# Rolling the middle turns of an attention stage into a two-turn loop

## What was changed

The turns b = 2 to 13 become a loop of six passes, each with an even and an odd turn; b = 14 is written out behind it. Inside the loop `b` is a register, so wait values and DRAM addresses that contain it are computed on registers at run time. Which buffer a turn uses stays a constant of the body. It holds for all five engines.

```diff
                 turn(0, 0, FIRST)
                 turn(1, 1, SECOND)
-                for b in range(2, B - 1):
-                    turn(b, b % 2, MIDDLE)
+                with eng.Fori(2, B - 3, 2) as b:
+                    turn(b, 0, MIDDLE)
+                    turn(b + 1, 1, MIDDLE)
+                turn(B - 2, 0, MIDDLE)
                 turn(B - 1, 1, LAST)
                 turn(B, 0, AFTER)
```

## What the kernel has to compute

```python
# attention: q, k, v projections, 16 heads of 32, softmax over 77 keys
scores = einsum('bhnd,bhmd->bhnm', q, k) * scale
o = einsum('bhnm,bhmd->bhnd', softmax(scores), v)
x = x + tanh(g_xattn) * (o @ Wo.T + bo)            # q from layernorm(x)
# feed-forward, 512 -> 2048 -> 512
hidden = layernorm(x) @ W1 + b1
imag = w_imag * sin(theta + hidden * 0.1)
q = hidden + (cos(theta) * w_real + sin(theta) * w_imag) * imag * 0.1
x = x + tanh(g_ffn) * (relu(q) @ W2 + b2)
```

## The kernel as it stood

| | |
|---|---|
| time, median of 3 | 2243.6 us (2242.31 to 2246.98) |
| the profiled execution's own time | 2246.98 us |
| its span in the trace | 2245.2 us |
| mean granted TensorE clock | 0.996 |
| TensorE matmul busy | 2208.3 us, 98% |
| VectorE, ScalarE, GpSimd busy | 1401.9, 1207.8, 405.8 us |
| instructions | 31076 |
| instruction fetch queues (q8, q14) | 46 packets, 0.75 MB and 46 packets, 0.38 MB |

### One profiled run, no edit

One profiled execution on the slowest core, in us unless ns is written; L12 is line 12 of the kernel. 1 busy time (PEld: TensorE's weight loads), 2 busy tenths in 40 slices (PEclk: granted clock), 3 DMA queues, 4 the chain that ended last, 5 costly groups with the idle time before them and its releaser, 6 DMA issues.

```text
span 2245.2 us, 31076 instructions
## 1 busy us (share of the span) xinstructions
PE 2208.3 (98%) x10625; PEld 1850.1 (82%) x10625; DVE 1401.9 (62%) x2536; ACT 1207.8 (54%) x3571; POOL 405.8 (18%) x341
## 2 busy tenths in 40 slices
PE   8989999999999989999999999999999999999999
PEld 6778888888888877888888888888888888888887
DVE  4566777677677657656656556566566565565654
ACT  3477777777777746444444444444444444444443
POOL 4133333333333311101101001011011010110110
PEclk9999999999999999999999999999999999999999
DMA  7613333333332332110101101101001011011010
GB/s 222 186 34 99 83 85 99 84 84 83 103 81 83 98 124 86 38 56 2 56 19 37 56 19 37 56 19 37 30 26 56 19 37 56 19 37 56 0 38 19
DMA packets 136678, 137.97 MB, mean 61 GB/s; under 512 B 66128, under 2 KB 80988, under 8 KB 136586
## 3 DMA queue, kind: packets, MB, share of 16 engines
q1 hardware_dynamic: 134810, 136.16, 19.8%
q0 software_dynamic: 1344, 0.64, 0.2%
q10 hardware_dynamic: 432, 0.04, 0.0%
HBM read 93.13 MB, written 43.65 MB: 61 GB/s over the span
## 4 chain that ended last, share of the span: by engine, by line
PE 62%; DVE 1%; ACT 1%; issue 0%; ACTq 0%
PE m_bank L56 30%; PE pair_bank L56 30%; PE t_bank L1228 1%; DVE w_split L1330 0%; DVE hidden L1357 0%; ACT relu L1290 0%; DVE turns L1353 0%; ACT hidden L1299 0%; ACT turns L1301 0%; DVE stats L170 0%; DVE relu L1340 0%; DVE sine L1350 0%; ACT L1306 0%; ACT sine L1306 0%; ACT w_split L1286 0%
## 5 line engine op out<-in xcount | busy, mean ns | idle before, releaser
L56 PE MATMUL m_bank<-xT,w_split 128*128 128x512 f32 x3072 | 743.6, 391 | 3.9 <-DVE w_split L1330 3.9
L56 PE MATMUL pair_bank<-w_split,relu 128*128 128x512 f32 x3072 | 738.5, 389 | 2.0 <-DVE relu L1340 1.9
L56 PEld LDWEIGHTS pair_bank<-w_split,relu 128*128 128x128 f32 x3072 | 576.1, 188 | 123.6 <-issue 2.3
L56 PEld LDWEIGHTS m_bank<-xT,w_split 128*128 128x128 f32 x3072 | 576.3, 188 | 123.2 <-DVE w_split L1330 4.4
L1306 ACT ACTIVATE sine<-turns 128x512 f32<-128x512 f32 x256 | 161.8, 632 | 384.0 <-DVE turns L1353 384.0
L1290 ACT ACTIVATE relu<-hidden 128x512 fp32r<-128x512 f32 x256 | 161.9, 632 | 370.8 <-PE m_bank L56 285.9
L993 ACT ACTIVATE exps<-pair_bank,exp_bias 128x77 f32<-128x77 f32 x1024 | 318.7, 366 | 62.2 <-DVE exp_bias L1039 62.0
L1340 DVE SCALAR_TENSOR_TENSOR relu<-hidden,relu 128x512 fp32r<-128x512 f32 x256 | 181.3, 708 | 265.4 <-ACT relu L1290 265.4
L1357 DVE SCALAR_TENSOR_TENSOR hidden<-sine,sine_gain,hidden 128x512 f32<-128x512 f32 x256 | 197.1, 770 | 170.0 <-ACT sine L1306 170.0
L190 POOL TENSOR_TENSOR rstd<-var_eps,minus_half 128x4 f32<-128x4 f32 x32 | 38.2, 1195 | 1219.9 <-DVE var_eps L186 1219.9
L993 ACT ACTIVATION_READ_ACCUMULATOR exps<-pair_bank,exp_bias 128x1 f32 x1024 | 254.7, 249 | 0.0
(11 more groups left out here) (118 smaller groups left out, 1942.9 us busy)
## 6 DMA issues: line engine op xcount, KB each, us to landing
x_in<-in_x_dram SPq DMA_DIRECT2D x16, 1024.0 KB, 5.6
residual<-in_x_dram SPq DMA_DIRECT2D x64, 256.0 KB, 2.8
x_scratch<-residual SPq DMA_DIRECT2D x64, 256.0 KB, 2.0
x_in<-x_scratch SPq DMA_DIRECT2D x16, 1024.0 KB, 5.5
residual<-x_scratch SPq DMA_DIRECT2D x64, 256.0 KB, 3.6
out_dram<-residual SPq DMA_DIRECT2D x64, 256.0 KB, 2.1
w_chunk<-in_L_ffn_W_dram SPq DMA_DIRECT2D x16, 512.0 KB, 3.6
k_scratch<-kT SPq DMA_DIRECT2D x16, 308.0 KB, 4.8
```

Source lines behind the costliest of these rows:

```text
L56: mm = pe.matmul(out, stationary(s), moving(m), start=first and n == 0, stop=last and n == len(PASSES) - 1)
```

## Forecast, written ahead of the run

The prediction took TensorE to bound the attention stage's middle turns; 2243.6 us plus 0 for fetch and 0 to 1 us, with a little room for ScalarE's and VectorE's jumps, gave 2244.4 us, 8 times in 10 within 2240 to 2251.

## On the chip

New time over old: 1.0064, so slower.

The changed kernel takes 2259.31 us (median of 4, 2257.52 to 2260.37) against 2243.7 us (median of 4) for the kernel before: a ratio of 1.0064, 95% interval [1.0051, 1.0078]. It is slower by 15.6 us. The span of the profiled execution grew from 2245.2 to 2257.7 us; that execution is the fastest of its four and the one before the slowest of its four, so the traces show 12.5 us of it.

The account below looks back on a forecast made before the run.

Parts of the forecast that it names:

- TensorE is the bound of the middle turns: Attention stage, middle turns: TensorE busy for all 50 us of the window, other engines waiting; less to fetch returns 0.
- The jump costs TensorE under 0.1 us: Loop jumps, priced from the feed-forward stage's batch ends 88.86 and 88.84 us apart: six jumps cost below 0.5 us.
- It removes instructions to fetch: Rolled attention turns: fewer instructions to fetch, but TensorE waited for nothing there, so the gain is 0.
- A little room for ScalarE's and VectorE's jumps: Attention loop: these jumps sit in tighter chains than in the feed-forward stage; small allowance beside the 0 to 1 us sum.
- The queue should keep pace: Sync engine's queue, attention turns: 34.8 us of work in 43.21, 8.4 us spare over 49 transfers; register addresses cost little.
- The strongest way to the other side: Sync queue: register arithmetic of 0.25 us per transfer overruns spare time by 4 us a turn, near 2290 us; slower: 0.16.

## Afterwards

### Why the prediction was wrong

The prediction was no change: 2244.4 us, 2240 to 2251, with 0.78 for a change within 0.2%. The time was 2259.3 us, 15.6 us slower. The main cause is the five jumps back, in bodies whose start must be fetched again: each stops ScalarE for 2.2 to 2.5 us and the sync engine for 3.0 to 3.2 us. With the same twelve turns on registers and a single jump on each stream (a body of six turns) the kernel took 2247.7 us, 3.7 us over the one before; four jumps fewer took away 11.9 of the 15.6 us.

**TensorE is the bound of the middle turns: right.** Outside the jumps it is busy for all of a 50 us window, before and after. That is also why delays on others passed straight to the time: there is no spare time to catch up in. In the trace of the changed kernel TensorE's loads of x for transposition, which it does at fixed places of a turn, fall behind by 13.6 us over the attention stage.

**"The jump costs TensorE under 0.1 us", taken as the price for all engines: this step failed.** I took the price of a jump from the feed-forward loop, whose batches end every 88.85 us, and let TensorE stand for five engines: ScalarE's and VectorE's jumps got at most 1 us in all, and the sync engine's had no term. For TensorE the price was right; its own jump is free with the two-turn body. For ScalarE and the sync engine it was 2.2 to 2.5 and 3.0 to 3.2 us, five times each. "It removes instructions to fetch" was right for TensorE and wrong for the other four engines taken together. The instruction queues from 300 to 640 us show why; kernel before, changed kernel, and the one with a body of six turns:

```profile
q8 instruction: 15, 0.25, 0.3%
q14 instruction: 18, 0.15, 0.1%
```

```profile
q14 instruction: 39, 0.32, 0.3%
```

```profile
q8 instruction: 18, 0.29, 0.4%
q14 instruction: 34, 0.28, 0.3%
```

Queue q8 falls silent exactly when TensorE's stream is a two-turn loop (27 packets in the whole execution in each of three such kernels, 46 in those where only another engine's stream was rolled), so it feeds TensorE, and its two turns are held once fetched. Six turns are not: q8 goes on, and TensorE stood still for 2.98 us at the jump. Queue q14, which feeds others, does the opposite: 39 packets instead of 18, because ScalarE's and the sync engine's two turns are fetched anew in every pass. In the feed-forward stage of the changed kernel, from 900 to 2200 us, with six jumps on each of four engines, it is

```profile
q8 instruction: 8, 0.13, 0.0%
q14 instruction: 7, 0.06, 0.0%
```

So those loops were held on all engines, and their free jumps said nothing of a longer body. They are short: 210 instructions on ScalarE, 230 on VectorE, and 35 on the sync engine, whose loop there has one batch a pass. The Trainium skill ("Runtime: NRT & Kernel Launch", section "Instruction fetch mechanics") states this rule: an engine holds 512 instructions, TensorE 2048, in a first-in first-out store filled in blocks of 256, and a taken branch to a target that is not held must wait for a fetch. The traces agree on the wait: 0.67 us for the sync engine's jump with a one-turn body, 3.0 us with two turns; no stop of TensorE with two turns (some 1040 instructions), 2.98 us with six (some 3110). They do not bear out 512 as a safe size: the sync engine's two turns are 323 instructions and ScalarE's 376, and both were fetched anew at every jump. The longest body held on an engine other than TensorE was VectorE's 230. Where between 230 and 323 the limit lies, and whether it moves with where the blocks begin, no run shows.

**"A little room for ScalarE's and VectorE's jumps": the mechanism was named and mis-sized.** I gave all of it about 1 us. ScalarE's five stops are 11.7 us, and five waits of TensorE of 1.6 to 2.0 us, 8.9 us together, follow them. Rolled alone, ScalarE's stream made the kernel 8.4 us slower (2252.6 us). It copies transposed probabilities just at the top of a turn, where TensorE needs the bank back soon: of a stop of 2.44 us, 1.88 us reached TensorE. VectorE, TensorE and GpSimd rolled in addition brought 2253.7 us, within the interval of ScalarE alone. That ScalarE's stop is a fetch is seen with only its stream rolled: q14 carries 29 packets from 300 to 640 us, 18 before, and one of them comes in during each of the five stops, 0.87 to 0.90 us after the jump. No run had a shorter body on ScalarE. VectorE's part of the term was right: its two turns are 194 instructions, and its jumps took 0.27 or 0.28 us.

**"The queue should keep pace": wrong in two terms.** I priced a register address at nothing, from four residual loads. Value and key pieces are dearer: the loads of x inside one pass lie 42.96 us apart on a queue that never waits, where I had summed 34.8 us of work for a turn, so the price is about (43.0 - 34.8) / 49 = 0.17 us a transfer, just the 0.17 us that I had called spare. That alone costs little: with the one-turn body on the sync stream, register addresses and all, the kernel took 2245.7 us, a ratio of 1.0009 [1.0000, 1.0018], over these twelve turns. But it left no room for the second term, 3.0 us of jump a pass. The queue's pass takes 89.5 us against TensorE's 86.4; rolled alone, the sync stream made the kernel 10.9 us slower (2255.0 us). The delay reaches TensorE by a path that I had not looked at: late residual rows hold up GpSimd's bias addition, and the scaling of probabilities stands behind it in the same stream.

**The strongest way to the other side** had the queue overrun by register arithmetic of 0.25 us a transfer, which gave 2290 us. It named the right queue and the wrong quantity: it was 0.17 us together with the jump.

**The sum.** The two causes alone give 8.4 and 10.9 us, together 15.6, less than their sum of 19.3. While TensorE stands for ScalarE, the queue catches up: in the changed kernel the waits on GpSimd's probabilities that occur with the sync stream alone are gone, and GpSimd waits 61.5 us for residual rows from 200 to 760 us instead of 272.5. From TensorE's pace I read the 13.6 us as 9.8 us at the five jumps, 1.8 us of lower clock behind one of them, and 2.0 us in small delays of 0.1 to 0.8 us, which I put down to the late queue. This last term was read from the trace and not isolated.

### What to carry to other kernels

Before rolling turns of an engine's stream into a loop, ask for each engine by itself whether the body stays held: count its instructions, waits and register operations too (here 230 were held and 323 were not, on engines other than TensorE), and look for instruction-queue packets that go on within existing loops. A jump in a held body is nearly free, and one in a longer body stops that engine for 2 to 3 us, so put it where that engine has such idle time, shorten the body (the sync stream did not need the even and odd turn), or leave the stream written out. Judge the queue's spare time and the jump together, and follow an in-order helper engine from what it waits for to what stands behind it.

### What the runs showed of the hardware

- The price of a jump back depends on the body: 0.67 us of pause for one turn and 3.0 us for two on the sync engine, 163 and 323 instructions, with 15 against 33 instruction packets on q14 between 300 and 640 us.
- At the jumps of a two-turn body, with one stream rolled, ScalarE's next instruction starts 2.4 to 2.6 us after the jump and the sync engine's 2.5 to 2.7, with an instruction packet on q14 about 0.9 to 1.0 us after the jump. Where the body was held it starts 0.25 us (sync engine, one turn) or 0.27 us (VectorE, two turns) after.
- A wait of TensorE of 2 us can cost almost as much again. In the changed kernel, after a wait of 1.97 us, the granted clock was 0.53 of full, near the lower level of 1.2 GHz, in the window from 540 to 542 us, and 12 matmuls took 4.58 us against 2.88 to 3.01 elsewhere:

```profile
539.34 0.66 PE L895 MATMUL t_bank<-ident,probs 128*128 128x128 f32 x4 [1.97 <-DVE probsT L1031]
539.75 4.58 PE L56 MATMUL m_bank<-xT,wqT 128*128 128x512 f32 x12
...
540.00:542.00 2.00, 2.00 (x6) 1.57 (x6) 1.93 (x5) 1.69 (x8) 0.00 (x0) 0.53 0.14 39
```

  The other four waits, of 1.6 to 1.9 us, had no such fall. One execution of each kernel was traced, so how often it comes is not shown; it is not in the count of waits.
- A value piece with its address in registers takes about 0.95 to 1.0 us of the sync queue against 0.81 to 0.86 with a constant address, and some 0.2 us more passes between groups of transfers.
